# Attention and a ternary FFN on eight cores: pairs of scores issued two at a time at every fourth position

## What was changed

Pairs k = g/2 were issued at every even position. Now the pairs g/2 and g/2 + 1 are both issued at every position divisible by four. The list of bank users follows. VectorE's loop is not touched: it takes pair g/2 at every even position, so the second pair of a double issue is taken two positions later.

```diff
         for g in range(FIRST, POS):
-            if g % 2 == 0 and g < 64 * NW:
-                slots.append((g, ("s1", g // 2)))
+            if g % 4 == 0 and g < 64 * NW:
+                slots += [(g, ("s1", g // 2)), (g, ("s1", g // 2 + 1))]
             slots += [(g, ("unit", v)) for v in UNIT.get(g, [])]
             slots += [(g, e) for e in MISC.get(g, [])]
...
                     m.then_inc(*p_unit.up(v))
-                if g % 2 == 0 and g < 64 * NW:
+                if g % 4 == 0 and g < 64 * NW:
                     pair(g // 2)
+                    pair(g // 2 + 1)
                 for e in MISC.get(g, []):
                     shared(e)
```

## The computation

```python
xn = layernorm(x)
q = (xn @ Wq.T)                      # 8 heads x 256
lat = xn @ Wkv_down.T                # 64 wide; k = lat @ Wk_up.T, v = lat @ Wv_up.T
attn = softmax(q k^T / 16)           # full 4096 x 4096, per head
x + (attn @ v) @ Wo.T + down(silu(gate(xn)) * up(xn))
# gate, up, down: weights rounded to -1, 0, 1 times their mean magnitude,
# activations rounded to 8 bits per row (inner width 4096)
```

## Baseline

| | |
|---|---|
| time, median of 3 runs | 2777.84 us (2772.3 to 2826.99) |
| the profiled execution's own time | 2765.72 us |
| its span, slowest core (core 0) | 2764.2 us |
| spans of the eight cores | 2742.1 to 2764.2 us |
| TensorE busy | 2442.7 us, 88% |
| VectorE busy | 2059.7 us, 75% |
| ScalarE busy | 1545.4 us, 56% |
| GpSimd busy | 1087.6 us, 39% |
| pairs' maxima, L896 | 384, 457.2 us in all, 1218 ns each |
| pairs' matmuls, L685 | 768, 155.2 us in all; last one at 733.3 us |

### Its profile

One profiled execution on the slowest core, in us unless ns is written; L12 is line 12 of the kernel. 1 busy time (PEld: TensorE's weight loads), 2 busy tenths in 40 slices (PEclk: granted clock), 3 DMA queues, 4 the chain that ended last, 5 costly groups with the idle time before them and its releaser, 6 DMA issues.

```text
span 2764.2 us, 54496 instructions; the slowest of 8 cores (2742.1 to 2764.2 us)
## 1 busy us (share of the span) xinstructions
PE 2442.7 (88%) x15822; PEld 1059.9 (38%) x15942; DVE 2059.7 (75%) x2864; ACT 1545.4 (56%) x2325; POOL 1087.6 (39%) x1441
## 2 busy tenths in 40 slices
PE   4698889898848998999999999899999999999998
PEld 2233222222313444444444444444444444444443
DVE  5854798999637777777778777777877877787753
ACT  4366888888835555555555555555555555555510
POOL 6211056676872333333333333333333333333331
PEclk9799999999969999999999999999999999999999
DMA  8543766666566877777778777887877877889732
GB/s 219 126 75 100 199 178 194 201 206 198 162 161 119 155 144 138 146 147 150 151 153 154 141 143 143 139 153 149 157 145 145 146 139 142 161 148 161 142 79 62
DMA packets 933950, 412.67 MB, mean 149 GB/s; under 512 B 887680, under 2 KB 888832, under 8 KB 929568
## 3 DMA queue, kind: packets, MB, share of 16 engines
q1 hardware_dynamic: 901168, 306.53, 57.8%
q0 software_dynamic: 32496, 102.64, 13.4%
HBM read 180.52 MB, written 24.82 MB: 74 GB/s over the span
## 4 chain that ended last, share of the span: by engine, by line
PE 48%; DVE 19%; issue 14%; POOL 8%; ACT 7%; DMA 3%; DVEq 1%; ACTq 0%; POOLq 0%; another core or an unknown queue 0%; SPq 0%
PE psF L797 9%; PE psF L762 9%; PE psF L773 9%; DVE smf L954 7%; PE psF L821 4%; PE psF L860 4%; DVE smf L896 3%; PE psF L834 3%; ACT ptb L1169 3%; PE psF L847 3%; PE psF L685 3%; POOL stg L1396 2%; PE psF L660 2%; POOL stg L1398 2%; ACT stg L1196 2%
## 5 line engine op out<-in xcount | busy, mean ns | idle before, releaser
L1169 ACT ACTIVATE ptb<-psF,smf 128x1024 bf16<-128x1024 f32 x640 | 702.2, 1113 | 654.5 <-DVE smf L954 647.3
L954 DVE TENSOR_REDUCE smf<-psF 128x1 f32<-128x1024 f32 x640 | 751.6, 1216 | 103.7 <-PE psF L860 102.6
L896 DVE TENSOR_REDUCE smf<-psF 128x2 f32<-128x1024 f32 x384 | 457.2, 1218 | 116.1 <-PE psF L685 112.0
L773 PE MATMUL psF<-w,xr 128*128 128x512 fp8e4 x2048 | 524.8, 382 | 11.8 <-DVE stg L997 11.8
L762 PE MATMUL psF<-w,xr 128*128 128x512 fp8e4 x2048 | 526.9, 382 | 3.3 <-DVE stg L1008 3.1
L797 PE MATMUL psF<-w,stg 128*128 128x512 fp8e4 x1984 | 491.8, 387 | 27.1 <-DVE stg L997 27.1
L1214 ACT ACTIVATE ptb<-psF 128x512 bf16<-128x512 f32 x768 | 417.1, 606 | 120.5 <-PE psF L821 110.6
L1366 POOL TENSOR_TENSOR osb<-osb,smf 128x260 f32<-128x260 f32 x160 | 98.9, 618 | 636.2 <-ACT osb L1183 631.6
L821 PE MATMUL psF<-tb,lat_b 65*128 65x512 bf16 (+1 forms) x747 | 291.9, 394 | 43.6 <-ACT ptb L1214 41.3
L847 PEld LDWEIGHTS psF<-latv_b,tb 128*128 128x128 bf16 x5120 | 245.0, 99 | 158.7 <-issue 13.1
L997 DVE SCALAR_TENSOR_TENSOR stg<-stg,psF 128x512 f32<-128x512 f32 x256 | 174.9, 683 | 163.6 <-ACT stg L1196 163.0
(11 more groups left out here) (109 smaller groups left out, 2147.9 us busy)
## 6 DMA issues: line engine op xcount, KB each, us to landing
stg<-WdT SPq DMA_DIRECT2D x64, 512.0 KB, 5.0
xr<-x POOLq DMA_DIRECT2D x33, 512.0 KB, 5.6
stg<-x SPq DMA_DIRECT2D x32, 512.0 KB, 7.1
stg<-WgT SPq DMA_DIRECT2D x32, 512.0 KB, 4.8
stg<-WgT POOLq DMA_DIRECT2D x16, 1024.0 KB, 6.7
stg<-WuT SPq DMA_DIRECT2D x32, 512.0 KB, 5.0
stg<-WuT POOLq DMA_DIRECT2D x16, 1024.0 KB, 6.9
stg<-x POOLq DMA_DIRECT2D x31, 512.0 KB, 6.2
```

Source lines behind the costliest of these rows:

```text
L773: m = pe.matmul(fbank(up_use(u)), xqT[tc % 2][:, dc * 128:(dc + 1) * 128], wu8[:, dc * NI + isl * 512: dc * NI + (isl + 1) * 512], start=( ...
L896: ve.tensor_reduce(mx[n % 2].rearrange("pp (x c) -> pp c x", c=8)[:, c, j * 2: j * 2 + 2], bank(slot_bank["s1", k1], 2).rearrange("pp (h k ...
L954: ve.tensor_reduce(negu[:, v % 32:v % 32 + 1], bank(slot_bank["unit", v], 2), axis=AX.X, op=ALU.max, negate=True).then_inc(*v_unit.up(v))
L1169: ac.activation(pr[r % 3][:, o:o + 1024], bank(slot_bank["unit", v], 2), AF.Exp, bias=negu[:, v % 32:v % 32 + 1]).then_inc(*a_unit.up(v))
```

## A guess before measuring

No engine was taken as free: VectorE, busy 394 of 433 us, capped any TensorE saving at its 39 us idle. Terms -13 (joins) +15 (query products) +3 (bias jobs) gave +5 us: 2783 us, range 2757 to 2808.

## On the chip

The kernel now needs 1.7% more time.

| | before | after |
|---|---|---|
| time, all executions | 2802.41 us median (2772.3 to 2865.31) | 2826.53 us median (2820.07 to 2827.22) |
| ratio, after to before | | 1.0172, 95% interval 1.0157 to 1.0187 |
| profiled execution's own time | 2765.72 us | 2820.07 us |
| its spans, eight cores | 2742.1 to 2764.2 us | 2802.6 to 2818.5 us |

Every ratio, and every cost in us taken from two medians further on, leaves out executions in which a die was disturbed; the medians given beside the ratios do not. On 2777 us, 1.0172 is some 48 us: the change made the kernel slower, within 2%, beyond what the measurement leaves open.

What follows compares the result with a forecast made beforehand.

Steps and rivals of the forecast that it cites:

- The saving at each join: Joins of two pairs back to back, positions 64 to 767: 0.21 us saved each, 37 us at most, 13 us expected.
- The query products: 24 at positions 4m+3, right ahead of the second pair at 4m+4: it waits 0.8 us, 0.6 after the saving; 15 us.
- 3 us for the bias rows: The 11 bias jobs, placed like the query products, may cost 3 us more than they save.
- The step that failed: Elsewhere, second pairs need VectorE two positions earlier; its waits may become TensorE's, without a price if VectorE stays fed.
- The bound: From 300 to 733 us, saving TensorE time can shorten the stretch by at most VectorE's 39 us of idle time.
- The other side: TensorE's gain kept in full outside the query jobs and copies early enough: about 30 us less, 2748 us.

## Afterwards

### Why the prediction was wrong

The forecast was 2783 us, 5 us more than before, with 2757 to 2808 as its range; the measured ratio gives some 2825 us. The main cause of the measured outcome: banks 0-1 and 2-3 of PSUM, the two halves that the pairs of score matmuls share with the query products and bias rows, were a buffer of depth two between TensorE and the engines that empty it, and the double issue takes both halves at one moment. The second pair then waits, and everything behind it in TensorE's queue waits too. On core 1 it waits for ScalarE's copies of query products (23.3 us against 2.4 before, nearly all of it in positions 72 to 203), and from position 340 on for VectorE's last row maximum (36.1 us against 16.2). The first half of this was shown directly: with the copies put ahead of the exponentials, positions 72 to 203 of the changed kernel fell from 178.3 to 155.2 us. The second was shown in part. With the maxima cut from 1.22 to 0.69 us, what the change costs from position 340 on fell from 31.0 to 2.0 us in the profiled executions; over the repeated ones, the cost less what positions 72 to 203 lose fell from 24 to 9 us, and from 20 to 10 us with the copies already moved. Some 10 of the 48 us have no cause shown.

- **The saving at each join**, 0.21 us for not stepping out of and into a pair: right, measured at 0.22 us (0.85 us for a double pair, where two singles took 1.28 and passed one plain step of 0.21 more). No run shows it in the time. With halved maxima TensorE's busy time in 428 positions of core 1 was 16.6 us less in the changed kernel, part of it by a higher clock, and the stretch was no shorter.
- **The query products**, forecast at 0.6 us for each of 24, 15 us, and 3 us for the bias rows: the mechanism was right and so was the wait, 0.8 us a pair (23.3 us over 29). The term was mis-sized in its count and its netting. Of the query products from position 72 on, all 28 held a second pair (the kernel's table has 25 at positions 4m+3 and three at 4m+2); and I took 0.2 us of saving off each, which did not show. Positions 72 to 203 lost 24.3 us in place of 15 to 18. The granted clock fell there from 1.00 to 0.98, by the two levels in the trace (1.2 and 2.4 GHz) some 7 of 178 us at the lower one, which costs at most 4 us, as an estimate.
- **The step that failed** is the next one: that the second pair's need of VectorE "may turn waits of VectorE into waits of TensorE, without a price of its own if VectorE stays fed", with 13 us of gain taken from VectorE's idle time. VectorE did not stay fed. Its idle time ahead of the maxima, in positions 340 to 768 of core 1, rose from 14.3 to 46.3 us, beside a growth of the stretch by 33. The timeline shows how: when VectorE has one more thing to do (a weight slab of 0.68 us, a sum of 1.2 us), the second pair stands still; TensorE then has eight matmuls to issue before it brings the next pair; VectorE empties both halves in 2.4 us and finds nothing. That in the kernel before a late maximum was met by the other half is how I read it, not a thing that a run isolates.
- **The bound** on which the saving rested, VectorE's 39 us of idle time, was read as room to gain. It was slack that kept three engines going: VectorE was busy 93% of positions 340 to 768 on core 1, TensorE 91%, ScalarE 86%, and cutting VectorE's work there by 104 us (halved maxima in the kernel before) shortened the whole execution by only 24 us.
- **The other side**: the way that I named there was to a faster kernel; no range end stood for a loss of VectorE's feed.

Part of the growth from position 340 on came with the clock. Its mean grant was 0.99 before and 0.95 after on core 1. With two levels, 1.2 and 2.4 GHz, 0.95 over 355 us is some 35 us at the lower level and 0.99 over 322 us some 6; at half speed the 29 us more cost at most 15 us of the 33, as an estimate. Two cores with the same grant, 0.98, are 19 us apart (328.4 before, 347.3 after). Whether the falls follow from the longer stalls or would have come anyway is not shown: the kernel before with only its copies moved was granted 0.94 to 0.98 there on its six complete cores, the changed kernel 0.94 to 0.98 too, and the kernel before as it stood 0.98 to 1.00.

The Trainium skill, "TensorEngine Tiling (Array Packing)", PSUM Bottleneck, says that tiling speeds up TensorE but not the emptying of PSUM, which may become the limit once TensorE is four times as fast. The two kernels here tile alike, so they do not test that; the trace agrees in the smaller point that TensorE's join became 0.22 us shorter and the emptying did not, the maxima staying at 1.22 us.

### What to carry to other kernels

Where a producer and a consumer take turns on two buffers, grouping the producer's work in twos uses up the depth of the buffer: count, before the saving, what the second item of the group must wait for, and what the in-order queue behind it carries for other engines. Look also for rare users of the same buffers (here a query product every fourth position), whose place relative to the group decides whether the group stalls each time. Three engines at 86 to 93% in one loop are not one bottleneck with room beside it; idle time of the busiest can be the slack that absorbs uneven work. And before a stretch of two profiled executions is compared, compare their granted clocks in it, and check the difference against the repeated times.

### What the runs showed that I had not expected

- Cutting a maximum from 1.22 to 0.69 us, 104 us less work for VectorE in one stretch, made that stretch of the kernel before no shorter between two profiled executions (323.3 and 325.2 us), at a lower clock in the second, though the kernel as a whole came out 1.2% faster (0.9819 to 0.9951).
- Moving ScalarE's copies ahead of the exponential of the same position helps the kernel before too: 0.9967 (0.9947 to 0.9986), with 5 us in positions 72 to 203.
- Profiled executions of nearly the same program differ by 19 us in positions 340 to 768 (323.3 and 342.3 us), and core by core the time there goes with the granted clock: 321.1 to 328.5 us at 0.98 to 1.00 in the one, 331.2 to 350.0 us at 0.94 to 0.98 in the other.
